# Two graph layers on one core: seven turned groups for eight, row factors two slots on, scratch by head

### Which function is being tuned?

```python
# layer 0: masked attention, 8 heads of 32
h = relu(layernorm(x))
Q, K, V = proj(Wq, bq), proj(Wk, bk), proj(Wv, bv)
scores = where(adj == 0, -inf, Q @ K.T * 32 ** -0.5)
x = x + softmax(scores) @ V @ Wo.T + bo
# layer 1: edge attention; a_k is chosen by the edge's kind
h = relu(layernorm(x))
e_k = leaky_relu((h * a_k) @ h.T, 0.2)          # k = 0 .. 3
alpha = softmax(where(adj == k + 1, e_k, -9e15))
x = x + alpha @ h
```

### What was edited?

Group 2 is no longer turned. The row factors of the quads whose last group is turned go to slots 19 and 35 instead of 17 and 33, and their scaling always stands ahead of the tile's turn or copy. Each turned head goes out to the scratch and comes back by itself. The statistics of the front move from slots 34, 35, 38 and 39 to 34, 38 and 39, and its aggregate joins its shift in slot 40. The front's load stands behind the swap of group 8.

```diff
--- before.py
+++ after.py
@@ -32,7 +32,7 @@
 FLAG = 13
 EDGE = 13
 AFTER_SUM = tuple(EDGE + 7 + 4 * t for t in range(8))
-SWAPPED = tuple(range(2, 10))
+SWAPPED = tuple(range(3, 10))
 BATCH = 4 * 16
 TURNED = tuple(HG * g + h for g in SWAPPED for h in range(2))
 PLAIN = tuple(t for t in range(TILES) if t not in TURNED)
@@ -55,7 +55,7 @@
 
 def rows_slot(quad):
 
-    return 16 * quad + (17 if 4 * quad + 3 in SWAPPED else 16)
+    return 16 * quad + (19 if 4 * quad + 3 in SWAPPED else 16)
 
 
 def result_slot(t):
@@ -233,7 +233,7 @@
             return pt[:, edge_place(t), NT // 2 * c:NT // 2 * (c + 1), :]
 
         settled = sem("settled")
-        bounced = sem("bounced")
+        bounced = pair("bounced")
         bounce = nc.dram_tensor("bounce", [2, 4, HD, 2, 4, P * 2], F, kind="Internal").ap()
         turn_made, parked, w_back = sem("turn_made"), sem("parked"), sem("w_back")
         swapped = sem("swapped")
@@ -328,23 +328,27 @@
 
             def swap_blocks(b, g):
 
-                sp.wait_ge(turn_made, len(TURNED) * b + turned_before(HG * g + 2))
-                settle(sp)
                 half, n = g % 2, SWAPPED.index(g)
-                for a in range(4):
-                    sp.dma_start(bounce[half, :, :, :, a, :].rearrange("c j h w -> j h c w"),
-                                 turned[HD * a:HD * (a + 1), :, :, :, :].rearrange("p h c m j -> p h c (m j)")
-                                 ).then_inc(bounced, 16)
-                sp.wait_ge(bounced, BATCH * (len(SWAPPED) * b + n + 1))
-                settle(sp)
-                sp.wait_ge(av, GROUPS * b + g)
-                settle(sp)
-                sp.dma_start(pt[:, 0:2, :, :].rearrange("p h m n -> p (h m n)"),
-                             bounce[half].rearrange("c j h a w -> (c j) (h a w)")).then_inc(swapped, 16)
+                for h in range(2):
+                    sp.wait_ge(turn_made, len(TURNED) * b + turned_before(HG * g + h) + 1)
+                    settle(sp)
+                    for a in range(4):
+                        sp.dma_start(bounce[half, :, :, h, a, :].rearrange("c j w -> j c w"),
+                                     turned[HD * a:HD * (a + 1), h, :, :, :].rearrange("p c m j -> p c (m j)")
+                                     ).then_inc(bounced[h], 16)
+                for h in range(2):
+                    sp.wait_ge(bounced[h], BATCH * (len(SWAPPED) * b + n + 1))
+                    settle(sp)
+                    if h == 0:
+                        sp.wait_ge(av, GROUPS * b + g)
+                        settle(sp)
+                    sp.dma_start(pt[:, h, :, :].rearrange("p m n -> p (m n)"),
+                                 bounce[half, :, :, h, :, :].rearrange("c j a w -> (c j) (a w)")).then_inc(swapped, 16)
 
             def restore(b):
-                sp.wait_ge(bounced, BATCH * len(SWAPPED) * (b + 1))
-                settle(sp)
+                for h in range(2):
+                    sp.wait_ge(bounced[h], BATCH * len(SWAPPED) * (b + 1))
+                    settle(sp)
                 park(True)
 
             def store(o, t):
@@ -373,7 +377,6 @@
                 settle(sp)
                 edge_adj(o, 0, base)
                 edge_adj(o, 1, base)
-                swap_blocks(b, 2)
                 swap_blocks(b, 3)
                 edge_adj(o, 2, base)
                 swap_blocks(b, 4)
@@ -390,10 +393,9 @@
                 store(o, 2)
                 edge_adj(o, 6, base)
                 store(o, 3)
+                swap_blocks(b, 8)
                 if later:
                     front_load(b)
-                swap_blocks(b, 8)
-                if later:
                     sp.wait_ge(y_out, 16 * (NT * o + 4))
                     settle(sp)
                     front_load_x1(b)
@@ -449,12 +451,12 @@
                 load_adj(0, t, t)
                 if t == 2:
                     second_stacks(0, 1)
-                if t > 2:
+                if t > 3:
                     swap_blocks(0, t - 1)
             load_xf(1, 3)
             swap_blocks(0, 7)
+            swap_blocks(0, 8)
             front_load(0)
-            swap_blocks(0, 8)
             front_load_x1(0)
             for t in range(NT - 1):
                 if t == 1:
@@ -874,8 +876,8 @@
                 dve.wait_ge(exped, TILES * b + t + 1)
                 if t == TURNED[0] and first:
                     dve.wait_ge(parked, BATCH)
-                if t % HG == 0 and (t > TURNED[0] or not first):
-                    dve.wait_ge(bounced, BATCH * (len(SWAPPED) * b + SWAPPED.index(t // HG)))
+                if t > TURNED[1] or not first:
+                    dve.wait_ge(bounced[t % HG], BATCH * (len(SWAPPED) * b + SWAPPED.index(t // HG)))
                 settle(dve)
                 nc.vector.transpose(turned[:, t % HG, :, :, :].rearrange("p c m j -> p m c j"),
                                     sm[:, ring(t), :].rearrange("p (m c j) -> p m c j", m=NT, c=4)
@@ -1060,7 +1062,7 @@
                     if earlier and s == 2:
                         norm(o, QUADS - 1, bank("rows", QUADS - 1))
                     for quad in range(QUADS - 1):
-                        if s == rows_slot(quad) + 1 and 4 * quad + 3 not in SWAPPED:
+                        if s == rows_slot(quad) + 1:
                             norm(b, quad, bank("rows", quad))
                     for kind, n in ahead[s - 1] + behind[s - 1] if s and s - 1 not in PROMPT else ():
                         if kind != "edge":
@@ -1074,9 +1076,6 @@
                         turn(b, s, not earlier)
                     elif s // HG not in SWAPPED:
                         copy(b, s, not earlier)
-                    for quad in range(QUADS - 1):
-                        if s == rows_slot(quad) + 1 and 4 * quad + 3 in SWAPPED:
-                            norm(b, quad, bank("rows", quad))
                     for kind, n in behind[s]:
                         if kind == "edge":
                             evacuate(kind, n)
@@ -1090,11 +1089,11 @@
                         general = read_flag(o)
                     if s == 30:
                         flag_rows(b)
-                    if later and s in (34, 35, 38, 39):
-                        front_stats(b + 1, {34: 3, 35: 2, 38: 0, 39: 1}[s])
-                    if later and s == 39:
+                    if later and s in (34, 38, 39):
+                        for n in {34: (3,), 38: (2,), 39: (0, 1)}[s]:
+                            front_stats(b + 1, n)
+                    if later and s == 40:
                         front_aggregate(b + 1)
-                    if later and s == 40:
                         front_shift(b + 1)
                     if s == HG * FLAG + HG + 1:
                         flag_cell(b, bank("av", FLAG))
@@ -1224,7 +1223,7 @@
                 pe.wait_ge(pt_made[0], len(PLAIN) * b + plain_before(HG * (g + 1)))
                 pe.wait_ge(pt_made[1], len(PLAIN) * b + plain_before(HG * (g + 1)))
                 if g in SWAPPED:
-                    pe.wait_ge(swapped, 16 * (len(SWAPPED) * b + SWAPPED.index(g) + 1))
+                    pe.wait_ge(swapped, 32 * (len(SWAPPED) * b + SWAPPED.index(g) + 1))
                 if g == 0:
                     pe.wait_ge(v_made, 4 * (b + 1))
                 for m in range(NT):
```

### What does the profiler show before the change?

One profiled execution on the slowest core, in us unless ns is written; L12 is line 12 of the kernel. 1 busy time (PEld: TensorE's weight loads), 2 busy tenths in 40 slices (PEclk: granted clock), 3 DMA queues, 4 the chain that ended last, 5 costly groups with the idle time before them and its releaser, 6 DMA issues. The chain is left out here.

```text
span 3839.9 us, 95256 instructions
## 1 busy us (share of the span) xinstructions
PE 3317.8 (86%) x32048; PEld 2735.8 (71%) x32048; DVE 2821.6 (73%) x5366; ACT 2448.7 (64%) x4548; POOL 1113.1 (29%) x568
## 2 busy tenths in 40 slices
PE   5688989889898998989888898998989889898976
PEld 4476767767776776767777776776767777776765
DVE  4677777777877777777777877777777777777762
ACT  4576766757676576756757666676766757676641
POOL 1232322324223232422324232232412324223212
PEclk8899999999999999999999998999999999999987
DMA  5745646465564646646565564746646566465501
GB/s 135 210 126 155 171 129 180 127 196 153 142 179 130 195 127 180 164 124 172 137 198 151 145 173 120 196 125 177 163 124 176 130 198 156 130 177 132 169 26 45
DMA packets 327494, 580.01 MB, mean 151 GB/s; under 512 B 36800, under 2 KB 218304, under 8 KB 308416
## 3 DMA queue, kind: packets, MB, share of 16 engines
q1 hardware_dynamic: 326848, 571.88, 54.4%
HBM read 303.31 MB, written 150.99 MB: 118 GB/s over the span
## 5 line engine op out<-in xcount | busy, mean ns | idle before, releaser
L868 DVE CUSTOM_DVE_ANT_0 sm<-ps,bias 128x1024 f32<-128x1024 f32 x1024 | 1246.0, 1217 | 71.6 <-DVE turned L880 31.1
L593 ACT ACTIVATE sm<-sm,mn 128x1024 f32<-128x1024 f32 x1024 | 1179.2, 1153 | 78.2 <-DVE mn L868 76.9
L604 ACT COPY pt<-pT 128x512 f32<-128x512 f32 x768 | 446.1, 581 | 810.7 <-PE pT L1218 714.8
L1206 PE MATMUL ps<-ks,qs 96*128 96x512 f32 x2048 | 761.5, 454 | 162.7 <-DVE mn L868 150.8
L1218 PE MATMUL pT<-ident,sm 128*128 128x128 f32 x6144 | 830.5, 279 | 77.7 <-ACT pt L604 54.7
L520 POOL TENSOR_SCALAR gbias<-adj_half 128x512 bf16<-128x512 int32 x256 | 493.3, 1927 | 1343.8 <-DVE mn L991 699.3
L1218 PEld LDWEIGHTS pT<-ident,sm 128*128 128x128 f32 x6144 | 710.2, 142 | 234.1 <-ACT pt L604 83.4
L503 POOL TENSOR_SCALAR bias<-adj_half 128x512 bf16<-128x512 int32 x256 | 492.4, 1923 | 755.7 <-DMA adj_half<-in_adj_dram 698.8
L1237 PE MATMUL pG<-pt,v 128*32 128x128 f32 x16384 | 545.6, 288 | 75.7 <-DMA pt<-bounce 41.6
L1237 PEld LDWEIGHTS pG<-pt,v 128*32 128x32 f32 x16384 | 467.0, 116 | 169.9 <-DMA pt<-bounce 67.9
L1206 PEld LDWEIGHTS ps<-ks,qs 96*128 96x128 f32 x2048 | 351.6, 196 | 260.7 <-DVE mn L868 184.7
(11 more groups left out here) (102 smaller groups left out, 3720.2 us busy)
## 6 DMA issues: line engine op xcount, KB each, us to landing
adj_half<-in_adj_dram SPq DMA_DIRECT2D x512, 256.0 KB, 3.6
bounce<-turned SPq DMA_DIRECT2D x512, 256.0 KB, 4.2
pt<-bounce SPq DMA_DIRECT2D x128, 1024.0 KB, 5.0
ks<-parts SPq DMA_DIRECT2D x384, 128.0 KB, 2.4
qs<-parts SPq DMA_DIRECT2D x384, 128.0 KB, 2.9
x<-in_x_dram SPq DMA_DIRECT2D x16, 1024.0 KB, 5.7
out_dram<-x SPq DMA_DIRECT2D x128, 128.0 KB, 4.7
wqk<-ks SPq DMA_DIRECT2D x60, 256.0 KB, 4.4
```

Source lines behind the costliest of these rows:

```text
L593: nc.scalar.activation(sm[:, ring(t), :], sm[:, ring(t), :], ACT.Exp, scale=-1.0, bias=mn[:, t:t + 1], accum_out=den[:, t:t + 1]).then_inc ...
L604: nc.scalar.copy(pt[:, place(t), 0:NT // 2, :], pT[0][:, :].rearrange("p (m n) -> p m n", n=P)).then_inc(pt_made[0], 1)
L868: nc.vector.tensor_tensor_reduce(out=sm[:, ring(t), :], in0=ps[t % 2][:, :], in1=bias[:, node, :], scale=1.0, scalar=3e38, op0=ALU.add, op ...
L1206: last = nc.tensor.matmul(ps[t % 2][:, c * HALF:(c + 1) * HALF], qs[0:ROWS, head, node * P:(node + 1) * P], ks[0:ROWS, head, c * HALF:(c + ...
```

### What were the times without the change?

| | |
|---|---|
| median of 3 runs | 3853.26 us (3851.81 to 3860.5) |
| profiled execution, its time | 3841.71 us |
| profiled execution, span | 3839.9 us |
| mean granted TensorE clock | 0.952 |
| PE, PEld busy | 86%, 71% |
| DVE, ACT, POOL busy | 73%, 64%, 29% |
| POOL rstd of the front (L526), mean | 1659 ns x16 |

### What did the forecast say?

The bound alternates where the change acts: VectorE in slots 8 to 13, TensorE from slot 14. Terms -0.5 + 2 + 3.4 - 1 + 1 - 1 = 3.9 us, over 15 batches 58 us, gave 3795 us, range 3755 to 3836.

### Faster or slower?

The kernel now needs 4.0% less time.

The changed kernel takes 3697.59 us (median of 4 runs, 3694.88 to 3705.8) against 3852.53 us (median of 4): ratio 0.9598, 95% interval 0.9576 to 0.9621.

The account below looks back on a forecast made before the run.

Parts of the forecast that it names:

- beyond the 0.84 us counted, 1 us a batch: Scratch: group 2's part of its 41.6 us wait goes, the others shrink; 1 us a batch besides group 2's 0.84 us wait.
- Group 2 plain: Slots 8 to 14: added copies and transposes cost 0.5 us a batch; the product's move to slot 12 returns about 2 us.
- 6 us of room: Where group 2 becomes plain: TensorE gains 16 transposes, 2.2 us, in a stretch said to have 6 us of room.
- The row factors: Moved to slots 19 and 35: edge products' wait on ot's scaling goes, 3.4 us a batch; edge products 4, 12 return 1.
- The joined shift: Slot 40: statistics and shift joined, VectorE waits for POOL's 1.66 us but has slack just behind; 1 us a batch charged.

### Why the forecast of 58 us was too small by 97 us

**The main cause.** The change's largest part is that each turned head goes through the scratch by itself. With only that undone, both heads of a group again going together in one load, the kernel took 3790.99 us, a ratio of 0.9859 to the kernel before against 0.9598 for the whole change: 100 us of the 155. The profiled executions of the two are 84 us apart (3783.75 and 3700.19 us), and TensorE's wait for the scratch, which the whole change has not on its list, is 71.9 us in the slower one. Whether the smaller pieces or the earlier start of the first head does it was not taken apart.

**The step that failed.** The prediction allowed the scratch "beyond the 0.84 us counted, 1 us a batch", because TensorE's wait for it was 41.6 us in all. With it whole and the rest of the change in place, a batch took 5.0 us more (225.63 against 220.60 us), and TensorE waited 71.9 us for the scratch instead of 41.6. So a wait listed before a change bounds what its removal gives only while all else stays. A reading of this, not tested apart, is that TensorE came late to those products before, because it had stood for the scaling of `ot` and at the seam between two batches; with only the branch at the seam made fast (by 32 idle instructions in the kernel before) the wait was 48.0 us. The DMA issues show the latency itself: 4.2 us out and 5.0 us back, and 2.5 and 4.6 us for the halved pieces. That is 2.1 us less behind the last turn of each of seven groups, an estimate of at most 14.7 us a batch, of which 5.0 us were seen.

**The step that was missing.** The forecast had no term for the seam between two batches. The branch that closes TensorE's loop took 3.0 to 4.1 us at 11 of 13 seams before, and at most 0.47 us after. Most of it hid in the wait on masks, which fell from 150.8 us to 82.7 us; some 30 us of the fall are the branch's, as the kernels told of next show, and the rest was not taken apart. With group 2 turned again the slow branch came back, and the kernel took 3752.81 us; with 32 more instructions in TensorE's code, in a branch that is never taken, it went away again, the kernel took 3710.25 us and the wait on masks fell from 150.5 to 121.0 us. So 44 us hang on where the code lies, not on what is run. The records of one instruction queue go with it: 346 packets of 16 KB in the kernel before and 345 with group 2 turned again, but 334 in each of the six kernels whose branch was fast at every seam. At the three fast seams of the first two kernels such a packet began 2.5 to 3.0 us ahead of the batch's first exponential; at their 23 slow seams none began in the last 7.9 us ahead of it. That the branch waits for a packet was not tested apart, and the trace does not say whose code it carries. The Trainium skill ("Runtime: NRT & Kernel Launch", Instruction fetch mechanics) says that a taken branch to a page outside the two at hand has to fetch that page first. The extra packet of each batch fits that, and so does its early start at the seams that were fast (0.46 us).

**Group 2 plain.** Forecast: 0.5 us lost and 2 us gained a batch. Slots 8 to 13 took 1.94 us more (17.90 against 15.96), about four times the charge. The transposes and their copies add hand-overs between TensorE and VectorE in a stretch where VectorE was busy 16.34 us of 18; that this is the reason was not tested. 32 idle instructions put there in the kernel before cost 2.0 us as well, though they hold TensorE's queue for some 4.6 us, twice what the transposes take; so "6 us of room" on TensorE was not room in the chain. The product did move to slot 12. The forecast took its gain from a batch in which it ran 3.28 us; before, it took 1.95 us in six of 16 batches, as it does in all of them after. With the unrun code in place, so that the branch stays fast, turning group 2 again cost 12 us (ratio 0.9630 against 0.9598, the intervals overlapping), where the forecast had 22.

**The row factors.** Forecast: 3.4 us gained and 1 us returned, 36 us in all. The edge products' old wait for the scaling of `ot`, 50.7 us, went, the new one on a result is 6.5 us, and with the row factors and their scaling alone put back the kernel took 3752.1 us (ratio 0.9755): 60 us. Right in kind, too small in size.

**The joined shift.** Forecast: 1 us lost a batch, for joining the front's aggregate to its shift in slot 40, on the ground that VectorE has slack behind it. VectorE waited 1.88 us for GpSimd, the copy of the edge tile behind it was late, and TensorE stood 2.09 us. With the aggregate back in slot 39 alone the kernel took 3674.86 us (ratio 0.9532), so the loss is 25 us and not 15.

**The sum.** Undone one by one, the row factors give 60 us, group 2 57 us (of which 44 are the branch) and the split scratch 100 us, and the joined shift takes 25: 192 us for 155. They are not additive. The front's load, moved behind the swap of group 8, was not undone alone. Slots 54 to 63 gave back 2.1 us a batch (29.89 against 27.75). What holds those slots was not taken apart.

**The clock.** In the 24 us stretch that holds group 2's product in the batch read, the granted clock was 0.80 before and is 1.00 after, and TensorE is busy 28.6 us less over the whole run with 256 matmuls more. What the clock gave was not taken apart from the waits. The mean clock does not rank the kernels: with the row factors put back alone it was 0.967 to 0.974, with group 2 turned again 0.953 to 0.956, and they took 3752.1 and 3752.81 us.

### What carries over to other kernels?

When a change removes several waits, do not cap each by its row in the old profile; ask which of the others TensorE will reach earlier, and set the latency in the DMA issues beside it. Look at the seam of a loop before reading a wait named after a semaphore that had long come: here the branch's own record showed up to 4.1 us. In an experiment on code placement, add instructions that never run, since 32 idle ones cost as much here (2.0 us a batch) as the transposes that they stood for (1.94 us).

### What did the runs show that was not expected?

- A loop branch of TensorE took 3.0 to 4.4 us or 0.34 to 0.48 us in kernels that differ by 32 instructions of code; in two kernels both occur.
- The same wait on the scaling of `ot` (50.7 us, 30 times) stood in kernels of 3852 and of 3752 us.
- Scratch DMAs of half the size landed in 2.5 us for 4.2 us on the way out, but in 4.6 us for 5.0 us on the way back.
- An instruction on TensorE's queue that only counts a semaphore took 0.15 us from one start to the next, 2.3 us for 16 in a row.
